# Two all-engine meetings between the layers of a sandwich of attention and mixture-of-experts layers

## The diff under test

A semaphore `phase_done` is added, and a function in which an engine drains its own pipeline, adds 1 to the semaphore and waits until all five engines have done so. Every engine's program calls it after the first expert stage and again after the middle layer.

```diff
@@ -456,6 +456,7 @@
         prep = sem("prep")
+        phase_done = sem("phase_done")
         stored = sem("stored")
@@ -466,10 +467,20 @@
         LOADS = 10, 11, 5
+        ENGINES = 5
+        PHASES = ("experts0", "mid")
+
+        def phase(eng, n):
+
+            eng.drain().then_inc(phase_done, 1)
+            eng.wait_ge(phase_done, ENGINES * (n + 1))
+
         def program(eng, attention, experts):
             attention(layers[0])
             experts(0)
+            phase(eng, 0)
             attention(layers[1])
+            phase(eng, 1)
             attention(layers[2])
             experts(1)
```

## What the kernel has to compute

```python
x = x + 0.5 * ffn(_layernorm(x))     # layer 0: windowed attention + top-4 of 32 experts
x = x + attn(_layernorm(x))          # layer 1: two-part scores, causal, null key
x = x + 0.5 * ffn(_layernorm(x))     # layer 2: as layer 0

# ffn, cut
x = x + (attention(rmsnorm(x)) @ proj_w + proj_b)
h2 = rmsnorm(x)
topv, topi = top_k(h2 @ gate_w + gate_b, 4)
for e in range(32):
    y2 += combine[:, e] * (silu(g_e(h2)) * u_e(h2) @ W_down[e])
return x + y2
```

## Baseline

| | |
|---|---|
| median of 3 runs | 1280.93 us (1279.56 to 1281.97) |
| profiled execution's own time | 1281.97 us |
| its span | 1280.0 us |
| mean granted TensorE clock | 0.925 of full speed |
| busy: TensorE matmul / VectorE / ScalarE / GpSimd | 1027.0 (80%) / 825.1 (64%) / 556.3 (43%) / 602.6 (47%) us |
| chain that ended last | PE 64%, DVE 12%, issue 8%, POOL 7%, ACT 4%, DMA 3% |

### Profiler output for the unedited kernel

The page is one execution under the profiler, slowest core; times in us unless marked ns, Lnnn a source line. Parts: engine busy times, 40 slices in busy tenths (PEclk is TensorE's granted clock), DMA queues, the critical chain, the costliest instruction groups (busy, mean ns, idle before and its releaser), DMA issues.

```text
span 1280.0 us, 25287 instructions
## 1 busy us (share of the span) xinstructions
PE 1027.0 (80%) x7773; PEld 734.5 (57%) x7834; DVE 825.1 (64%) x2020; ACT 556.3 (43%) x2142; POOL 602.6 (47%) x762
## 2 busy tenths in 40 slices
PE   2799999998649981699999986999999989389850
PEld 2476666766437761455555554666676666267640
DVE  3788888986424431577777766888988875334424
ACT  0455655556412220355565552655555665222210
POOL 1424555654436776333343303245655553537772
PEclk9899999999959996799999997999999998789985
DMA  8122222110023330100000001122331110133314
GB/s 257 50 92 70 87 84 91 58 56 19 18 79 87 96 94 25 53 18 18 18 18 1 1 1 66 54 78 88 107 105 50 49 35 15 40 91 94 96 56 164
DMA packets 86239, 82.53 MB, mean 64 GB/s; under 512 B 15951, under 2 KB 66792, under 8 KB 86112
## 3 DMA queue, kind: packets, MB, share of 16 engines
q1 hardware_dynamic: 67072, 59.50, 15.5%
q0 software_dynamic: 10240, 17.35, 4.1%
q10 hardware_dynamic: 8800, 4.07, 1.2%
HBM read 39.22 MB, written 24.91 MB: 50 GB/s over the span
## 4 chain that ended last, share of the span: by engine, by line
PE 64%; DVE 12%; issue 8%; POOL 7%; ACT 4%; DMA 3%; SPq 2%; POOLq 0%; ACTq 0%; DVEq 0%
PE ps L809 11%; PE ps L764 7%; PE ps L826 7%; PE ps L696 6%; PE ps L791 6%; POOL answers L1633 5%; PE ps L903 5%; PE ps L730 4%; PE ps L718 3%; PE ps L922 3%; PE ps L756 2%; ACT prob L1356 2%; PE ps L837 2%; DVE shift L1075 2%; DVE xn L1005 2%
## 5 line engine op out<-in xcount | busy, mean ns | idle before, releaser
L1356 ACT ACTIVATE prob<-ps,shift 128x128 f32<-128x128 f32 (+1 forms) x768 | 311.8, 421 | 119.6 <-DVE shift L1075 118.9
L1633 POOL DMA_INDIRECT answers<-yraw,qT x192 | 187.8, 978 | 98.0 <-issue 52.4
L1075 DVE TENSOR_REDUCE shift<-ps 128x4 f32<-128x512 f32 (+1 forms) x192 | 182.7, 952 | 57.3 <-PE ps L764 25.0
L809 PE MATMUL ps<-tb,prob 128*128 128x128 f32 x1152 | 170.9, 284 | 0.7 <-ACT prob L1356 0.6
L1080 DVE COPY pT<-ps 128x512 f32<-128x512 f32 x192 | 131.8, 686 | 47.8 <-PE ps L809 47.4
L809 PEld LDWEIGHTS ps<-tb,prob 128*128 128x128 f32 x1152 | 122.9, 141 | 64.7 <-issue 60.1
L1356 ACT ACTIVATION_READ_ACCUMULATOR prob<-ps,shift 128x1 f32 x768 | 158.6, 207 | 0.0
L1583 POOL DMA_INDIRECT routed<-row_out,row_at x128 | 129.1, 1009 | 25.8 <-issue 22.9
L826 PE MATMUL ps<-pT,v 128*64 128x256 f32 x768 | 111.8, 397 | 11.3 <-issue 8.8
L764 PE MATMUL ps<-keyT,qT 64*128 64x256 f32 (+1 forms) x1024 | 120.3, 354 | 0.0
L1383 ACT ACTIVATE yraw<-ps 128x256 f32<-128x256 f32 x128 | 49.1, 383 | 154.2 <-PE ps L826 154.2
(11 more groups left out here) (156 smaller groups left out, 1770.8 us busy)
## 6 DMA issues: line engine op xcount, KB each, us to landing
swapped<-rot_b SPq DMA_DIRECT2D x160, 128.0 KB
qT<-routed SPq DMA_DIRECT2D x176, 68.0 KB
shared<-in_w_up SPq DMA_DIRECT2D x32, 256.0 KB, 3.1
shared<-in_w_down SPq DMA_DIRECT2D x32, 128.0 KB, 2.8
swapped<-answers SPq DMA_DIRECT2D x8, 512.0 KB, 3.7
shared<-answers SPq DMA_DIRECT2D x8, 512.0 KB, 6.8
answers<-yraw,qT POOLq DMA_INDIRECT x192
routed<-nothing ACTq DMA_DIRECT2D x1, 2244.0 KB, 11.4
```

The costliest lines, as they stand in the source:

```text
L809: last = pe.transpose(ps[:, BANK_SIDE + bank, h * P:(h + 1) * P], prob[:, s % 4, h, c * P:(c + 1) * P], ident)
L1075: dve.tensor_reduce(shift[:, lt % 2, 4 * g:4 * g + 4], score_view(L, s, lt), AX.X, ALU.max, negate=True)\
L1356: last = act.activation(prob[:, s % 4, h, 0:keys(lt)], score_view(L, s, lt)[:, h, :], ACT.Exp, bias=shift[:, lt % 2, one:one + 1], accum_o ...
L1633: pool.indirect_dma_start(answers, bass.IndirectOffsetOnAxis(rows_in[:, g % XSLOTS, b, R_ID:R_ID + 1].bitcast(U32), 0), ey[:, g % YSLOTS, ...
```

## A guess before measuring

The prediction took the cost to be what the two meetings add to the chain of waits, with no work removed: 2 x 0.3 = 0.6 us on 1280.9 gives 1281.5 us, range 1279.2 to 1284.2.

## On the chip

New time over old: 1.0052, so slower.

| | before | with the two meetings |
|---|---|---|
| median | 1281.08 us (7 runs, 1278.52 to 1284.07) | 1286.73 us (7 runs, 1285.68 to 1292.21) |
| ratio | | 1.0052, 95% interval 1.003 to 1.0074 (3.8 to 9.5 us) |
| profiled execution / its span | 1281.97 / 1280.0 us | 1290.64 / 1288.4 us |
| mean granted TensorE clock | 0.925 | 0.919 |

The kernel became slower: the medians lie 5.65 us apart.

A forecast was written before the change was run, and what follows sets the result against it.

The forecast's parts named there:

- The last to arrive is SyncE.: First meeting, after the first expert stage: SyncE's queue arrives last, waiting until the last indirect store has landed at 508.97.
- the sum, 0.6 us for both meetings: Cost of both meetings on the chain: 2 x 0.3 = 0.6 us on 1280.9, or 0.05%.
- 0.1 to 0.6 us for each meeting.: At each meeting, a drain, an increment and a wait cost 0.1 to 0.6 us, estimated from handovers.
- The memset moves beside the fetch.: First meeting: VectorE's 1.76 us memset moves behind it, beside the 3.81 us fetch, ending some 2 us ahead of it.
- The route to a slower kernel: Drain of 1.5 to 2 us on last queue, or GpSimd's outlasting the landing: 3.5 us, 1284.4 us; slower has chance 0.13.

## Review

### Why the prediction was wrong

**The main cause.** Each engine drains before it arrives at a meeting, and GpSimd's drain at the first meeting took 8.9 us from the end of its last indirect store's issue. The last answer landed at 510.3 us, and SyncE's fetch, with which the middle layer begins, went out at 518.03, 7.7 us later; in the kernel before it went out 0.09 us after the landing. With GpSimd's drain alone replaced by a plain increment, and both meetings kept, that gap shrank to 0.17 us and the kernel took 1280.76 us against 1282.39 us for the kernel before (ratio 0.9953 to 1.0009).

**"The last to arrive is SyncE."** This step failed, and it carried the sum, 0.6 us for both meetings where the medians moved by 5.65. The prediction took the queue whose visible work ends last for the last to arrive; but an arrival was work plus a drain, and GpSimd's drain ended 7.7 us after SyncE was ready. Its last visible work was over 1.2 us before the landing, so by visible work alone it looked early.

**"0.1 to 0.6 us for each meeting."** This was the size forecast for an engine's drain, increment and wait. Right for the second: the stretch from the last residual sum to the statistics grew from 0.21 to 0.43 us, by 0.22 us. At the first, without GpSimd's drain, it was 0.08 us (0.17 against 0.09), just under that. What was mis-sized is one term, GpSimd's drain behind indirect transfers, 8.9 us where the estimate came from handovers between ordinary operations. At the second meeting the same engine, with only ordinary operations since its last drain, drained in 0.1 us. The price went with what had gone through GpSimd before, not with the meeting.

**"The memset moves beside the fetch."** VectorE's clearing of a buffer, which needs none of the answers, was to be hidden by the fetch. Right: it ran from 518.50 for 1.76 us, and the fetch landed at 521.77.

**The route to a slower kernel was named, with too small a size.** The prediction gave, as its strongest rival, a slow drain on the last queue or a GpSimd drain that outlasts the landing, at 3.5 us for both meetings. The second of these is what happened; the first meeting alone measured 7.6 us more than before.

**What the drain's 8.9 us are.** No wait for the landing: with GpSimd made to wait until all its stores had landed, the drain that followed still took 8.89 us, and the kernel 1288.67 us against 1282.39. Nor does its work run down with time: with GpSimd's drain left out of the first meeting, its drain at the second, some 220 us later, ended 8.9 us behind its last operation, against 0.1 us in the changed kernel. It cost nothing there, since GpSimd's next result was not wanted for another 24 us. Not a fixed price either: behind 32 and 36 indirect stores a drain took 2.7 and 3.0 us, behind 64 indirect sends (the transfers by which the layer ahead hands its rows to the experts) 5.3, behind 96 stores with a drain ahead of them 7.9. That is 0.083 us for each indirect transfer since the last drain. The price does not fit everything: 4 and 8 stores took 1.3 to 1.7 us, 16 stores 3.6, and the 64 sends and 96 stores of the changed kernel 8.9 us where it gives 13.3. What the engine does in that time no record here shows.

**Where the size of the result comes from.** 7.6 us at the first meeting and 0.2 at the second are 7.9 us on the path; the measured ratio, 1.003 to 1.0074, is 3.8 to 9.5 us. Nothing else is needed. Added to the kernel before, with no meeting, the same drain delayed only GpSimd's own next result, the inverse square root in the layer norm, by 1.0 us, and the kernel took 1281.24 us against 1282.39 us (ratio 0.9964 to 1.0006).

**How the profile reads here.** The drain's bar of 24.3 us is no duration of a drain: it starts when the queue reaches the instruction, twelve stores early. The Trainium skill, "Perfetto Trace Analysis", section "Sequencer-only Instruction (DRAIN, etc)", says that the recorded start of such an instruction is the moment at which its semaphores are satisfied; by that the bar may well begin ahead of the engine's end, and the trace agrees: 493.73 against 509.11. The Trainium skill, "VectorE: DVE Perf Modes", section "The DRAIN you can't avoid", gives the drains that a profile shows from pre- and postamble as constant, about 12 ns on all five engines. The drains written into this kernel are others, and only SyncE's shortest, 13 ns, is of that size; the remaining bars were 0.1 to 0.8 us, and GpSimd's ended 8.9 us behind its last issue.

### What to carry to other kernels

Who arrives last at an all-engine meeting is found from the end of each engine's work plus its drain, and for a GpSimd that has issued many indirect DMAs that drain is microseconds long, even after the data has landed: price it by the number of such DMAs since its last drain (an estimate from these runs: some 0.08 us each between 32 and 96 of them, 8.9 us behind 160), not by a handover. Where the data is already guarded by a semaphore that counts landings, as here, GpSimd can arrive without a drain: the meeting then cost 0.08 us, and the drain was paid later, in idle time. A wait that ends last is paid in full, and the same wait next to idle time for little: the drain held the fetch up by 7.6 us at the meeting, GpSimd's own next result by 1.0 us with no meeting, and nothing at all at the second meeting.

### What was unexpected of the hardware

GpSimd's drain of 8.9 us, after everything that it had issued had landed, has been told. Beside it, the middle layer, which no kernel here changes, took, from the first fetch to the statistics that follow it, 257.2 us in the profile before (509.06 to 766.22), 256.1 after, and 251.2 in the run without GpSimd's drain at the first meeting (511.85 to 763.03). The stretch from 560 to 650 us, first of the kernel before, then of that run, shows it (us, then busy us and number of instructions of PE, PEld, DVE, ACT and POOL, then the granted clock, DMA share and GB/s):

```profile
560.00:650.00 90.00, 82.33 (x630) 51.77 (x635) 65.16 (x171) 49.94 (x218) 28.68 (x21) 0.94 0.06 19
```

```profile
560.00:650.00 90.00, 82.25 (x687) 53.93 (x683) 68.25 (x179) 53.60 (x235) 28.73 (x21) 1.00 0.07 19
```

In the run without GpSimd's drain TensorE's granted clock was 2.4 GHz throughout, in the kernel before its mean was 0.94 of that, and TensorE loaded 683 against 635 weights in the same 90 us. The missing 0.06 of 90 us is 5.4 us, an estimate that comes near the 6.0 us between the two layers. Two single profiles can therefore differ by some 6 us in a stretch that the change does not touch, as much as the whole effect here; the two profiles of this change differ by 8.4 us, the medians by 5.65.
